# Layer 1's attention ramp: half B's norm, transposes and queries one step earlier, and two of its four query products in other banks, copied by VectorE

## The diff under test

Half B's norm moves from step 6 to step 5 on VectorE, its transposes from step 7 to step 6, and its queries from the start of step 8 to the start of step 7; GpSimd computes the root for it before its first clamp and no longer before its third. Of the four query products, 4 and 5 stay in the ring and are copied by ScalarE. Products 6 and 7 go first, into banks 6 and 7, and VectorE copies them with the bias added (`queries_evac`). VectorE's copies accumulate no sums, so `guard_count` gets two reductions over 128 x 512 elements of the copied queries. The guard's two small products leave the ring for bank 6 and move from step 10 to the end of step 11; its means move from step 11 to step 12.

```diff
-        guard_in, guard_cnt, guard_tot, nan_known, ot_guarded = (
-            sem(n) for n in ("guard_in", "guard_cnt", "guard_tot", "nan_known", "ot_guarded"))
+        guard_in, guard_cnt, guard_tot, guard_sb, nan_known, ot_guarded = (
+            sem(n) for n in ("guard_in", "guard_cnt", "guard_tot", "guard_sb", "nan_known", "ot_guarded"))
+        q_dve = sem("q_dve")
...
             for n in range(STEPS):
...
-                if layer == 1 and n == 8:
-                    for i in range(4, 8):
+                if layer == 1 and n == 7:
+                    for i in range(4, 6):
...
-                if layer == 1 and n == 7:
+                if layer == 1 and n == 6:
...
-                if layer == 1 and n == 10:
-                    RING[1]["guard"] = len(RING[1])
...
-                if j == 2:
+                if j == 0:
                     rsqrt(2, 1)
...
             def queries_evac_ring(layer, i):
-                act.wait_ge(q_ps, 8 * layer + i + 1)
+                act.wait_ge(q_ps, 8 * layer + i + 1 + 2 * layer)
                 nc.scalar.activation(q4[:, i % 4, 512:1024], ps[:, ring_at(layer, ("q", i)), :], ACT.Identity,
...
             def guard_evac():
...
-                nc.scalar.activation(gsb[:], ps[:, ring_at(1, "guard"), 0:B + 1], ACT.Copy).then_inc(b_done, 1)
+                nc.scalar.activation(gsb[:], ps[:, 6, 256:256 + B + 1], ACT.Copy).then_inc(guard_sb, 1)
...
             def attention(layer):
                 def exp(j):
...
                 for n in range(STEPS):
...
-                    if layer == 1 and n == 8:
-                        for i in range(4, 8):
-                            queries_evac_ring(1, i)
+                    if layer == 1 and n == 7:
+                        queries_evac_ring(1, 4)
+                        queries_evac_ring(1, 5)
...
-                    if layer == 1 and n == 7:
+                    if layer == 1 and n == 6:
                         ln_evac_ring()
-                    if layer == 1 and n == 10:
+                    if layer == 1 and n == 11:
                         guard_evac()
...
+                def queries_evac(i):
+                    dve.wait_ge(q_ps, 8 + i - 1)
+                    nc.vector.tensor_scalar(q4[:, i % 4, 512:1024], ps[:, i, :], wcol(1, "bq")[:, i % 4:i % 4 + 1], None,
+                                            ALU.add).then_inc(q_dve, 1)
+
                 for n in range(STEPS):
+                    if layer == 1 and n == 7:
+                        queries_evac(6)
+                        queries_evac(7)
...
-                    if layer == 1 and n == 6:
+                    if layer == 1 and n == 5:
                         ln_normalise(2, 1)
...
                         guard_count()
-                    if layer == 1 and n == 11:
+                    if layer == 1 and n == 12:
                         guard_means()
...
             def guard_count():
-                dve.wait_ge(b_done, ring_no(1, ("q", 7)))
+                dve.wait_ge(b_done, ring_no(1, ("q", 5)))
+                dve.wait_ge(q_dve, 2)
+                for i in range(6, 8):
+                    ins = nc.vector.tensor_reduce(qk_sums[:, 8 + i:9 + i], q4[:, i % 4, 512:1024], axis=AX, op=ALU.add)
+                link(ins)
...
                 nc.vector.tensor_reduce(nan_rows[:], tn2[:], axis=AX, op=ALU.add).then_inc(guard_cnt, 1)
...
             def guard_means():
-                dve.wait_ge(b_done, ring_no(1, "guard"))
+                dve.wait_ge(guard_sb, 1)
...
-                if layer == 1 and n == 7:
+                if layer == 1 and n == 6:
...
             def second_queries():
...
-                for i in range(4, 8):
+                pe.wait_ge(m_sb, BB(1, 2))
+                for i in range(6, 8):
+                    mm(ps[:, i, :], wcol(1, "wq")[:, P * (i - 4):P * (i - 4) + P], xT[:, 512:1024],
+                       start=True, stop=True).then_inc(q_ps, 1)
+                for i in range(4, 6):
...
             def attention(layer):
...
                     if u == 0 and b % 4 == 0:
...
                         if b == 4:
-                            pe.wait_ge(b_done, ring_no(layer, ("q", 7)))
+                            pe.wait_ge(b_done, ring_no(layer, ("q", 5 if layer else 7)))
+                            if layer == 1:
+                                pe.wait_ge(q_dve, 2)
...
+                        if layer == 1 and b == 0:
+                            pe.wait_ge(q_dve, 1)
...
                 def o_transpose(n, b):
...
+                    if layer == 1 and b == 0:
+                        pe.wait_ge(q_dve, 2)
...
                 for n in range(STEPS):
...
-                    if layer == 1 and n == 8:
+                    if layer == 1 and n == 7:
...
-                    if layer == 1 and n == 10:
-                        pe.wait_ge(b_done, ring_no(1, "guard") - 3)
-                        pe.wait_ge(guard_in, 1)
-                        pe.wait_ge(guard_cnt, 1)
-                        mm(ps[:, ring_at(1, "guard"), 0:B], wcol(1, "wv")[0:DC, :], ctxsum[:], start=True, stop=True)
-                        mm(ps[:, ring_at(1, "guard"), B:B + 1], ones[:], nan_rows[:], start=True, stop=True).then_inc(guard_tot, 1)
...
+                    if layer == 1 and n == 11:
+                        pe.wait_ge(guard_in, 1)
+                        pe.wait_ge(guard_cnt, 1)
+                        mm(ps[:, 6, 256:256 + B], wcol(1, "wv")[0:DC, :], ctxsum[:], start=True, stop=True)
+                        mm(ps[:, 6, 256 + B:256 + B + 1], ones[:], nan_rows[:], start=True, stop=True).then_inc(guard_tot, 1)
```

## The program it belongs to

```python
x = x + L0_xattn(_layernorm(x), ctx_768, ...)
x = x + L0_ffn(_layernorm(x), ...)              # each token goes to one expert
x = x + L1_xattn(_layernorm(x), ctx_768, ...)
x = x + L1_ffn(_layernorm(x), ...)

def _L1_xattn_ref(query, key_value, Wq, bq, Wk, bk, Wv, bv, Wo, bo):
    q = (query @ Wq + bq).reshape(B, Nq, H, D).transpose(0, 2, 1, 3)
    k = (key_value @ Wk + bk).reshape(B, Nkv, H, D).transpose(0, 2, 1, 3)
    v = (key_value @ Wv + bv).reshape(B, Nkv, H, D).transpose(0, 2, 1, 3)
    attn = jnp.clip(jnp.einsum('bhqd,bhkd->bhqk', q, k) * scale, -CLAMP, CLAMP)
    attn = jax.nn.softmax(attn, axis=-1)
    attn = jnp.where(jnp.any(jnp.isnan(attn)), 1.0 / Nkv, attn)
    x = jnp.einsum('bhqk,bhkd->bqhd', attn, v).reshape(B, Nq, Cq)
    return x @ Wo + bo
```

## Where the time went without the edit

| what | value |
|---|---|
| time, median of 3 (lowest to highest) | 260.41 us (260.28 to 260.47) |
| the profiled execution: its own time, its span | 261.97 us, 260.2 us |
| busy: TensorE, VectorE, ScalarE, GpSimd | 89%, 57%, 48%, 26% of the span |
| granted TensorE clock, mean of the span | 0.954 |
| the chain that ended last: TensorE, VectorE, DMA | 77%, 10%, 7% |
| layer 1's steps 5, 6, 7 begin on TensorE at | 146.06, 148.96, 151.87 us |
| steps 8, 9, 10, 11, 12, 13 begin at | 162.42, 164.41, 166.59, 169.65, 171.76, 173.78 us |

### Its profile

One profiled execution on the slowest core, in us unless ns is written; L12 is line 12 of the kernel. 1 busy time (PEld: TensorE's weight loads), 2 busy tenths in 40 slices (PEclk: granted clock), 3 DMA queues, 4 the chain that ended last, 5 costly groups with the idle time before them and its releaser, 6 DMA issues.

```text
span 260.2 us, 6633 instructions
## 1 busy us (share of the span) xinstructions
PE 232.3 (89%) x2530; PEld 178.4 (69%) x2530; DVE 148.8 (57%) x459; ACT 126.0 (48%) x241; POOL 67.5 (26%) x91
## 2 busy tenths in 40 slices
PE   0979999999996999999995888889889999999993
PEld 0435757776755999998874664777766776776773
DVE  5824836866544575559438770787637834633143
ACT  0554366664674366655740345556445455442440
POOL 8510000001061067745431460645530100000000
PEclk9999999999998599999998558999999999999999
DMA  7999300000014002420001110112200000010001
GB/s 215 433 210 236 145 5 5 6 4 4 3 41 112 3 32 78 139 84 30 23 32 54 42 44 1 44 47 83 85 3 1 0 3 0 3 42 0 3 1 40
DMA packets 13375, 15.17 MB, mean 58 GB/s; under 512 B 1112, under 2 KB 12128, under 8 KB 13088
## 3 DMA queue, kind: packets, MB, share of 16 engines
q1 hardware_dynamic: 11344, 12.25, 16.9%
q0 software_dynamic: 960, 1.97, 2.3%
q10 hardware_dynamic: 1040, 0.52, 0.8%
HBM read 10.66 MB, written 3.95 MB: 56 GB/s over the span
## 4 chain that ended last, share of the span: by engine, by line
PE 77%; DVE 10%; DMA 7%; issue 3%; ACT 2%; POOL 0%; SPq 0%; DVEq 0%; ACTq 0%; POOLq 0%
PE ps L1191 11%; PE ps L1017 11%; PE ps L1179 11%; PE ps L1266 6%; PE ps L1057 6%; PE ps L927 6%; PE ps L1276 6%; PE ps L1025 4%; DVE mx L640 3%; PE ps L947 3%; DMA work<-moe_y 3%; DMA moe_y<-ys,tok_i 2%; PE ps L981 2%; DMA wa<-in_wa 2%; PE ps L1092 1%
## 5 line engine op out<-in xcount | busy, mean ns | idle before, releaser
L640 DVE TENSOR_REDUCE mx<-ps 128x4 f32<-128x512 f32 x64 | 41.1, 686 | 31.5 <-PE ps L1017 31.5
L472 ACT ACTIVATE PT<-ps 128x512 f32<-128x512 f32 x64 | 35.9, 590 | 36.1 <-PE ps L1025 36.1
L1017 PE MATMUL ps<-k,q 32*128 32x128 f32 x512 | 39.8, 302 | 9.0 <-DVE mx L640 5.4
L1017 PEld LDWEIGHTS ps<-k,q 32*128 32x128 f32 x512 | 34.1, 204 | 19.7 <-DVE mx L640 15.1
L1025 PE MATMUL ps<-q,k 32*128 32x128 f32 x512 | 40.8, 302 | 0.0
L1025 PEld LDWEIGHTS ps<-q,k 32*128 32x128 f32 x512 | 34.3, 203 | 1.9 <-issue 1.7
L900 DVE SCALAR_TENSOR_TENSOR xr<-ps,gates,xr 128x128 f32<-128x128 f32 x64 | 18.0, 344 | 26.8 <-PE ps L1191 26.8
L1191 PEld LDWEIGHTS ps<-proj,work 128*128 128x128 f32 x256 | 30.4, 192 | 4.1 <-issue 3.8
L583 ACT ACTIVATE work<-ps,fc 128x512 f32<-128x512 f32 x32 | 21.1, 684 | 21.3 <-PE ps L1179 20.0
L1191 PE MATMUL ps<-proj,work 128*128 128x128 f32 x256 | 31.3, 276 | 0.0
L1179 PE MATMUL ps<-xT,fc 128*128 128x512 f32 x64 | 30.1, 593 | 0.0
(11 more groups left out here) (149 smaller groups left out, 300.8 us busy)
## 6 DMA issues: line engine op xcount, KB each, us to landing
proj<-in_proj SPq DMA_DIRECT2D x1, 2048.0 KB, 11.8
fc<-in_fc SPq DMA_DIRECT2D x1, 2048.0 KB, 18.9
slots_x<-xs SPq DMA_DIRECT2D x2, 709.5 KB, 16.5
fc<-in_w SPq DMA_DIRECT2D x8, 129.0 KB, 2.3
proj<-in_w SPq DMA_DIRECT2D x8, 128.0 KB, 2.8
wr<-in_wr SPq DMA_DIRECT2D x1, 848.5 KB, 7.5
xs<-slots_x SPq DMA_DIRECT2D x2, 322.5 KB, 4.2
xs<-slots_x SPq DMA_DIRECT2D x2, 258.0 KB, 3.8
```

The lines of the kernel that those rows point to most:

```text
L472: nc.scalar.activation(PT[:, j % PTR, :], ps[:, ring_at(layer, ("st", j)), :], ACT.Exp, scale=SCALE).then_inc(b_done, 1)
L640: nc.vector.tensor_reduce(mx[:, b, 4 * g:4 * g + 4], ps[:, S_BANK(layer, j), :].rearrange("p (k m) -> p k m", m=M), axis=AX, op=ALU.max).t ...
L1017: ins = mm(ps[:, S_BANK(layer, 2 * n + i), P * k:P * k + P], q4[r:r + 32, k, L * b:L * b + L], k4[r:r + 32, k, M * b:M * b + M], start=Tru ...
```

## Timing with the edit

Faster: a run takes 1.3% less time than it did.

Against the kernel before, the changed kernel's ratio is 0.9874 (95% interval 0.984 to 0.9907). On the 260.41 us of before that is 257.1 us. The medians of 20 executions each were 259.26 us (255.46 to 262.13) and 261.92 us (260.08 to 264.38). Executions of one kernel differ by several microseconds here, and the ratio counts only those within 1.5% of each kernel's fastest, 10 of the changed kernel's 20 and 19 of the other's; by the medians of all 20 it would be 0.990.

A forecast was written before the change was run, and what follows sets the result against it. One serial chain in layer 1's ramp, from half B's norm through the queries to step 8, was taken as the bound; step 8 0.6 us sooner, less 0.4 us lost in steps 9 to 12, gave 260.2 us, range 258.9 to 261.3.

The forecast's parts named there:

- the sum for the ramp: Layer 1, up to step 8: earlier queries, less time lost at low clock, put step 8 near 161.8 us, 0.6 us sooner.
- its old length: Half B's norm on VectorE, moved ahead of step 6's maxima: from near 149.45 us to near 151.65, 2.2 us long.
- The give-back behind step 8: Steps 9 to 12: two reductions of about 0.64 us each on VectorE and the guard's products lose 0.4 us.
- The queries start 3.5 us sooner: Half B's query products on TensorE in layer 1's ramp: start put at 154.05 us, 3.5 us sooner.
- the norm's start: Half B's norm on VectorE, ahead of step 6's maxima: it should start near 149.45 us.
- the way from its end to the queries: From the norm's end near 151.65 us, through clip, transpose of maxima and copy of transposes, to queries at 154.05.
- The queries then take 5.4 us: Four query products on TensorE: two or more at half clock without the values ahead, 5.4 us against 3.96.
- the lucky end of the range: TensorE's clock in layer 1's ramp: an early rise would give 258.9 us; no chance of its own was stated.

## Afterwards

### Why the prediction was wrong

The kernel became 1.3% faster (0.9874, on 260.41 us 257.1 us), where 260.2 us and a range down to 258.9 were forecast. The main cause is the move of half B's norm, transposes and queries by one step, together with an early rise of TensorE's clock. The stretch from step 5 to step 8 went from 16.36 to 12.84 us in the traced executions, and the 3.5 us have two parts:

- The order of the work gave 1.8 us. With TensorE held at 2.4 GHz through the ramp, by spare products in its pauses that nobody reads, the stretch took 13.24 us in the kernel before and 11.44 with the move alone.
- The rest is the clock. In the changed kernel's first trace it rose near 151.0 us, and in the kernel before near 158.2, so the low clock cost the first 1.30 us (12.84 against 11.54 held) and the second 3.12 (16.36 against 13.24). Two later traces of the same changed kernel had a late rise and took 15.08 and 15.58 us. The early rise was thus luck as far as the runs show: the move did not bring it each time, and whether it makes it likelier is not shown.

What failed in the forecast is the sum for the ramp: it had step 8 begin 0.6 us sooner, and it began 3.5 us sooner after step 5. The queries began 1.2 us sooner than put, most of it because the norm was taken over at its old length, and they took 1.7 us less than put, since the clock had risen ahead of them. The give-back behind step 8 was also 0.3 us smaller.

Point by point:

- **The queries start 3.5 us sooner: too little.** Put at 154.05 us, 8.0 us after step 5 began. They started 6.8 us after it, with the early rise and the late one alike. Of the 1.2 us between, 0.8 is the norm, taken over at its old length of 2.2 us: in its new place it took 1.40 us. The rest is the norm's start (0.1) and the way from its end to the queries, 2.14 us against 2.40 put; on that way it was not the norm but step 6's scores and then ScalarE that the queries waited for. By the rows, a norm of 2.2 us in the new place would have put them off by about 0.5 us, an estimate. Before, the norm ran beside GpSimd's addition of the output bias (153.03 to 154.11 us), and one of its four operations, from 153.06 us, took 1140 ns where the shortest took 336. The rows below show both lengths. That the two engines disturb each other there was argued from these times and not tried. The Trainium skill, "Advanced Engine Details and Errata", section "VectorE Performance Modes", says that VectorE's second SBUF port is shared with GpSimd, and that GpSimd's instructions and those of VectorE that use both ports interfere with or block each other. The 1140 ns beside GpSimd's addition agrees with it; whether the norm used both ports no run here shows.
- **The queries then take 5.4 us, as two or more run at half clock: the term that failed most.** They took 3.70 us in the first trace, all at 2.4 GHz. With the late rise they took 5.91 and 6.41 us in two later traces of the same kernel, 0.5 to 1.0 more than put, since two queries and part of a third ran at half clock. So with the late rise the gain from step 5 to 8 was 1.3 and 0.8 us, near the 0.6 forecast for the start of step 8 but by errors that partly cancel; with the early one it was 3.5 us. The early rise was named, at 258.9 us, as the lucky end of the range, which took 1.3 us off where the queries alone came out 1.7 us shorter than put. From 258.9 those 0.4 us, the 1.2 us of the earlier start and the 0.3 us behind step 8 lead to 257.0, about what was measured.
- **0.4 us is given back between steps 8 and 12: mis-sized.** It was 0.07 us (9.41 against 9.34, from step 8 to step 12). The two reductions did come onto the path (1.20 us), but step 11 still began 0.47 us sooner after step 8 than before (6.76 against 7.23), since it no longer waits for the guard's copy; the guard's products took 0.54 us back ahead of step 12.
- **Two queries in other banks, copied by VectorE: no gain.** The forecast gave them none of their own. With the clock held, the whole change took 11.54 us and the shift alone 11.44; side by side on one chip, without that, the shift alone measured 0.9924 of before and the whole change 0.997.

The norm's four operations before, from the timeline and from the view of that line (shortest, median and longest in ns, then the first and last start):

```profile
152.25 2.21 DVE L623 TENSOR_SCALAR xn<-xr,mv,rstd 128x128 f32<-128x128 f32 x4
```

```profile
L623 DVE TENSOR_SCALAR xn<-xr,mv,rstd x4: 336/490/1140, 152.3 to 154.1; 128x128 f32<-128x128 f32 x4
```

GpSimd beside them, from the timeline of before:

```profile
153.03 1.08 POOL L357 TENSOR_TENSOR xr<-xr,wr 128x512 f32<-128x512 f32 x1
```

What stays open: how often the clock rises early. Among three traces of the changed kernel it did so once, and in two of the move alone never; the ratios of the changed kernel in three comparisons were 0.9825, 0.9874 and 0.997. Of the kernel before there is one trace in its own order, with a late rise. In 61 executions of it and 22 of the move alone the mean granted clock never passed the 0.967 of a late rise without another low clock, where 4 of 42 of the changed kernel had 0.976 to 0.98; that is a hint that the change makes the early rise likelier, and no proof, since the executions ran on several chips and a low clock elsewhere in the span hides it. What brings the early rise was not tried. The traces give one lead: step 6 began 7.2 us after the clock had fallen in the trace with the early rise, and 7.6 to 8.6 us after it in the four others of the changed kernel and of the move alone. One early rise is too few to call that the cause.

### What to carry to other kernels

Where TensorE's clock is low in a ramp, price the change at both clocks and compare kernels with the clock held (here by 17 or 18 spare products in its pauses): that took a difference of 0.8 to 3.5 us, by the execution, to one of 1.8. One trace tells the order of the work well and the moment of the clock's rise badly, so a second trace of the same kernel belongs to the evidence. A block that moves takes new neighbours: the norm's 2.2 us in the old place, beside GpSimd's addition, were 1.4 in the new one, so a length taken over from the old place is a guess.

### What the runs showed that was not expected

- The rise of TensorE's clock came 3.0, 8.4 and 9.4 us after the same point of the same instructions, in three executions of the changed kernel. In all three TensorE had worked from the start of step 6 through the transposes without a pause over 0.3 us, then paused 0.7 us ahead of the queries. The Trainium skill, "TensorE: Matmul & The Clock Gate", Part 1, says that the moment varies from run to run of the same kernel, by about 500 ns either way; the traces agree that it varies, and by far more. Counted from where the clock fell, there are two outcomes: by the windows of TensorE it stayed at 1.2 GHz for about 17.1 us in every trace with a late rise (141.1 to 158.2 in the kernel before) and for about 10.2 in the one with the early rise (140.7 to 151.0).
- Products that nobody reads, in pauses of TensorE, kept its clock at 2.4 GHz through layer 1's ramp and shortened the stretch from step 5 to 8 by 3.12 us in the kernel before and by 1.30 us against the changed kernel's early rise.
- Layer 1 began between 134.25 and 139.01 us in these traces, behind code that no kernel here changed: up to 4.8 us of difference that has nothing to do with the edit. A low clock between 82 and 94 us comes and goes among them (0.50 of full from 84 to 88 us in the kernel before), but it is not the whole of it: among the six traces that have it, layer 1 began between 135.35 and 139.01 us. Of the four without it, two had a low clock between 32 and 36 us instead (136.12 and 136.52 us), and the two with neither began at 134.25 and 135.07. The cause was not tried.
